# Eight-core oscillator, attention and feed-forward kernel: weight loads issued on another wait, two weight products placed elsewhere in TensorE's order, one combination by VectorE

## The edit

Four things change. SyncE issues the weight loads when the small array has landed, and no longer waits for ct and xf. In the tail, TensorE makes the product of wq2 and wk2 right behind the transposes of xn (bank 7), in place of a filler, and ScalarE evicts it before the first exp; the product for spread is made behind the second attention's scores (bank 1), and ScalarE evicts it behind the copies of ext2. In the residual of the second half, VectorE combines curb and less into comb, so that one product with id_four stands for two, and the first half's sum is finished before the second half's coupling products begin. The tile stir shrinks from 128x512 to 128x128 and is read four times over, and the counts of fillers change. The added tile comb and five semaphores are not shown.

```diff
@@ -71,8 +71,8 @@
 P_FROM_1 = -P_SHIFT * (1.0 - EPS_P * STEP / 2 * BETA) * SHARE / P_TIMES
 CORNER = math.sqrt(DT / (12.0 * UNIT_C * COARSE))
 
-WARM = [7, 1, 3, 1]
-WARM_TAIL = [0, 1, 1, 1, 1, 1, 1, 3, 1, 1]
+WARM = [8, 1, 3, 2]
+WARM_TAIL = [0, 0, 1, 1, 1, 1, 1, 2, 1, 1]
 GUESS_DECAY = 0.25
 STAGES = 4
 
@@ -129,7 +129,7 @@
         ones = sb("ones", [P, 1])
         mid_ones, mid_less, mid_t = [sb(n, [P, M + 1]) for n in ("mid_ones", "mid_less", "mid_t")]
         keep_p = sb("keep_p", [P, NC, M + 2])
-        stir = sb("stir", [P, BANK], F16)
+        stir = sb("stir", [P, P], F16)
         next_p = sb("next_p", [P, T])
         first = sb("first", [P, T])
         fine_bias, coarse_bias, corner_bias = [sb(n, [P, 1]) for n in ("fine_bias", "coarse_bias", "corner_bias")]
@@ -258,15 +259,17 @@
         def keep_warm(to, times):
 
             for _ in range(times):
-                mm(psum[:, to, :], stir[:, 0:P], stir[:, :], start=True, stop=True)
+                mm(psum[:, to, :], stir[:, :], stir[:, None, :].to_broadcast([P, BANK // P, P]), start=True, stop=True)
 
         def tail_pe(pe, s, warm=WARM_TAIL, again=False, last_fold=None):
-            keep_warm(2, warm[0])
             pe.wait_ge(s["xn_done"], 1)
             for c in range(NC):
                 last = nc.tensor.transpose(psum[:, 1 + 5 * c, 0:P], xn[:, c * P:(c + 1) * P], ident[:, :])
             last.then_inc(s["xnt_psum"], 1)
-            keep_warm(2, warm[1])
+            if not again:
+                pe.wait_ge(w2_in, 16 * 3)
+                pe.wait_ge(folded_out, 1)
+                mm(psum[:, 7, 0:P], wq2[:, :], wk2[:, :], start=True, stop=True).then_inc(a2_psum, 1)
 
             pe.wait_ge(s["xnt_dve"], 1)
             pe.wait_ge(s["xnt_act"], 1)
@@ -278,7 +281,7 @@
                 last.then_inc(s["z_psum"], 1)
             if last_fold is not None:
                 last_fold()
-            keep_warm(7, warm[2])
+            keep_warm(6, warm[2])
             pe.wait_ge(s["z_dve"], 1)
             pe.wait_ge(s["z_act"], 1)
             for k in range(NC):
@@ -288,21 +291,16 @@
             for k in range(NC):
                 last = mm(psum[:, 4, 0:N], xnt[:, k, :], wvo[:, k, :], start=(k == 0), stop=(k == NC - 1))
             last.then_inc(s["vo_psum"], 1)
-            if not again:
-                pe.wait_ge(w2_in, 16 * 3)
-                mm(psum[:, 0, 0:P], wq2[:, :], wk2[:, :], start=True, stop=True).then_inc(folded, 1)
-                pe.wait_ge(sel_done, 2)
-                mm(psum[:, 0, P:2 * P], sel[:, :], wo2_sb[:, :], start=True, stop=True).then_inc(folded, 1)
-            keep_warm(7, warm[3])
+            keep_warm(6, warm[3])
             pe.wait_ge(s["ex_done"], 1)
             nc.tensor.transpose(psum[:, 6, 0:T], ex[:, :], ident[:, :]).then_inc(s["ext_psum"], 1)
-            keep_warm(7, warm[4])
+            keep_warm(1, warm[4])
             pe.wait_ge(s["ext_done"], 1)
             pe.wait_ge(s["vo_done"], 1)
+            pe.wait_ge(a2_done, 1)
             mm(psum[:, 7, 0:N], ext[:, :], vo[:, :], start=True, stop=True).then_inc(s["o_psum"], 1)
             keep_warm(5, warm[5])
 
-            pe.wait_ge(folded_out, 4)
             pe.wait_ge(s["x1_done"], 1)
             mm(psum[:, 0, 0:N], a2[:, :], x1[:, :], start=True, stop=True).then_inc(s["z2_psum"], 1)
             for c in range(NC):
@@ -313,6 +311,10 @@
             pe.wait_ge(s["x1h_done"], 1)
             for c in range(NC):
                 mm(psum[:, 2 + c, 0:N], z2[:, c * P:(c + 1) * P], x1h[:, :], start=True, stop=True).then_inc(s["s2_psum"], 1)
+            pe.wait_ge(s["v2_done"], 1)
+            if not again:
+                pe.wait_ge(sel_done, 2)
+                mm(psum[:, 1, P:2 * P], sel[:, :], wo2_sb[:, :], start=True, stop=True).then_inc(carried_psum, 1)
             keep_warm(7, warm[7])
             for c in range(NC):
                 pe.wait_ge(s["ex2_done"], c + 1)
@@ -320,7 +322,6 @@
                     last = nc.tensor.transpose(psum[:, 4 + c, k * P:(k + 1) * P], ex2[:, c, k * P:(k + 1) * P], ident[:, :])
                 last.then_inc(s["ext2_psum"], 1)
                 keep_warm(7, warm[8])
-            pe.wait_ge(s["v2_done"], 1)
             for c in range(NC):
                 pe.wait_ge(s["ext2_done"], c + 1)
                 for k in range(NC):
@@ -359,6 +360,7 @@
                 weigh_at_once()
             else:
                 weigh(0)
+                pe.wait_ge(carried_done, 1)
                 weigh(1)
             pe.wait_ge(s["weighed_act"], 1)
             if again:
@@ -375,9 +377,9 @@
                               stop=(n == len(GATED_OF) - 1 and j == HALF // P - 1))
             last.then_inc(s["y_psum"], 1)
 
-        def fold_out(act, folds, to, of, scale=1.0):
+        def fold_out(act, folds, to, of):
             act.wait_ge(folded, folds)
-            nc.scalar.activation(to, of, ACT.Copy, scale=scale).then_inc(folded_out, 1)
+            nc.scalar.activation(to, of, ACT.Copy).then_inc(folded_out, 1)
 
         def tail_act(act, s, again=False):
 
@@ -398,13 +400,12 @@
             nc.scalar.activation(z[:, 1, :], psum[:, 3, 0:T], ACT.Copy).then_inc(s["z_act"], 1)
             if not again:
                 fold_out(act, 4, wvo[:, :, :].rearrange("p c n -> p (c n)"), psum[:, 0, :])
+                act.wait_ge(a2_psum, 1)
+                nc.scalar.activation(a2[:, :], psum[:, 7, 0:P], ACT.Copy, scale=DK ** -0.5).then_inc(a2_done, 1)
             act.wait_ge(s["nmax_done"], 1)
             nc.scalar.activation(ex[:, :], sm[:, :], ACT.Exp, bias=nmax[:, :], accum_out=rsum[:, :]).then_inc(s["ex_done"], 1)
             act.wait_ge(s["vo_psum"], 1)
             nc.scalar.activation(vo[:, :], psum[:, 4, 0:N], ACT.Copy).then_inc(s["vo_done"], 1)
-            if not again:
-                fold_out(act, 6, a2[:, :], psum[:, 0, 0:P], DK ** -0.5)
-                fold_out(act, 6, spread[:, :], psum[:, 0, P:2 * P])
             act.wait_ge(s["z2_psum"], 1)
             nc.scalar.activation(z2[:, :], psum[:, 0, 0:N], ACT.Copy).then_inc(s["z2_done"], 1)
             act.wait_ge(s["v2_psum"], 1)
@@ -417,6 +418,9 @@
             for c in range(NC):
                 act.wait_ge(s["ext2_psum"], c + 1)
                 nc.scalar.activation(ext2[:, c, :], psum[:, 4 + c, 0:N], ACT.Copy).then_inc(s["ext2_done"], 1)
+            if not again:
+                act.wait_ge(carried_psum, 1)
+                nc.scalar.activation(spread[:, :], psum[:, 1, P:2 * P], ACT.Copy).then_inc(carried_done, 1)
             nc.scalar.preload_act_table_set("silu_and_others")
             act.wait_ge(s["weighed_psum"], 1)
             nc.scalar.activation(weighed[:, 0, :], psum[:, WEIGHED_BANK[0], 0:HALF], ACT.Copy).then_inc(s["weighed_act"], 1)
@@ -507,8 +512,7 @@
         def _(sp):
             sp.dma_start(small[:, :], small_in).then_inc(s["cond_in"], 16)
             sp.dma_start(ct[:, :, :], coupling_t).then_inc(s["ct_in"], 16)
-            sp.wait_ge(s["ct_in"], 16)
-            sp.wait_ge(s["xf_in"], 16)
+            sp.wait_ge(s["cond_in"], 16)
             for dst, src in ((wqt, wq_t), (wkt, wk_t)):
                 sp.dma_start(dst[:, :, :], src).then_inc(s["qk_in"], 16)
             for dst, src in ((wvt, wv_t), (wo_sb, wo)):
@@ -737,6 +741,10 @@
                 dve.wait_ge(s["q_sum_done"], c + 1)
                 stt(out=curb[:, c, :], in0=both_sq[:, c, :], scalar=2.0 * SUM_TO - 6.0, in1=q_sum[:, c, :], op0=ALU.add,
                     op1=ALU.mult).then_inc(s["curb_done"], 1)
+            dve.wait_ge(s["curb_done"], NC)
+            dve.wait_ge(s["less_done"], NC)
+            stt(out=comb[:, :], in0=curb[:, 1, :], scalar=-1.0 / (48.0 * UNIT_F), in1=less[:, 1, :], op0=ALU.mult,
+                op1=ALU.add).then_inc(s["comb_done"], 1)
             for c in range(NC):
                 dve.wait_ge(s["grow_done"], c + 1)
                 dve.wait_ge(s["res_psum"], c + 1)
@@ -826,36 +834,38 @@
                 pe.wait_ge(s["q_done"], c + 1)
                 mm(psum[:, 2 + 2 * c, 0:P], q_end[:, c, 0:T], ident[:, :], start=True, stop=True).then_inc(s["q_tok_psum"], 1)
 
-            def stepped(m):
-                pe.wait_ge(s["less_done"], m + 1)
-                mm(psum[:, 5 + m, 0:T], id_four[:, :], less[:, m, :], start=False, stop=False)
+            def cornered(m):
                 mm(psum[:, 5 + m, 0:T], diag[:, ONE, :], held(corner[:, m, :]), start=False, stop=False)
 
             def coupled(k, m):
                 mm(psum[:, 5 + m, 0:T], ct[:, k, m * P:(m + 1) * P], th[:, k, :], start=False, stop=False)
 
-            def slowed_and_curbed(m):
+            def slowed(m):
                 pe.wait_ge(s["q_tok_done"], m + 1)
                 mm(psum[:, 5 + m, 0:T], q_tok[:, m * P:(m + 1) * P], m3[:, :], start=False, stop=False)
-                pe.wait_ge(s["curb_done"], m + 1)
-                mm(psum[:, 5 + m, 0:T], id_curb[:, :], curb[:, m, :], start=False, stop=True).then_inc(s["res_psum"], 1)
 
             to_token_major(0)
```

(24 more changed lines are left out.)

## The program it belongs to

```python
# 1. an oscillator of 256 cells is stepped over T=128 steps by RK4; q, p start at cond
def _derivative(q, p, drive, coupling, bias):
    i_couple = jnp.tanh(q) @ coupling.T
    dq = q - q ** 3 / 3.0 - p + drive + i_couple + bias
    dp = EPSILON * (q + ALPHA - BETA * p)
    return (dq, dp)
# its trace of q, [B, 128, 256], goes on
# 2. layernorm, causal attention with one head of 256, output projection, residual
x = x + attn(trace, qkv, o_proj, gamma, beta)
# 3. attention over the 256 features, Wq[1], Wk[1], Wv[1] of 128 x 8, mask = cond
q = xt @ Wq[1]; k = xt @ Wk[1]; v = xt @ Wv[1]
scores = jnp.einsum('bqd,bkd->bqk', q, k) / sqrt(8)
attn = softmax(scores * hmask + (1.0 - hmask) * -1e+30) * vmask
out = jnp.tile(attn @ v, (1, 1, 16)) @ Wo
# 4. feed-forward with 1024 inner features, residual
h = silu(gate) * up            # [gate, up] = out @ w_gate_up.T
x = x + h @ w_down.T
```

## The kernel as it stood

| | before |
|---|---|
| time, median of 3 runs | 44.54 us (44.1 to 44.86) |
| the profiled execution's own time | 44.3 us |
| its span, slowest core | 42.6 us (cores 0 to 7: 40.8, 41.3, 40.6, 41.2, 41.1, 42.6, 40.8, 42.6) |
| TensorE busy | 35.2 us, 83% of the span |
| VectorE, ScalarE, GpSimd busy | 21.0, 20.0, 8.4 us |
| the chain that ended last | TensorE 58%, VectorE 15%, DMA 10%, ScalarE 6%, issue 5% |
| coupling matrix ct, from issue to landing | 4.1 us; it lands at 5.33 us |
| issue of the first weight load (wqt) | 5.34 us, after ct and xf had landed |
| small array lands | 2.3 us after its issue at 0.75 us |
| first attention's exp (ex), end on ScalarE | 23.96 us |

### Its profile

One profiled execution on the slowest core, in us unless ns is written; L12 is line 12 of the kernel. 1 busy time (PEld: TensorE's weight loads), 2 busy tenths in 40 slices (PEclk: granted clock), 3 DMA queues, 4 the chain that ended last, 5 costly groups with the idle time before them and its releaser, 6 DMA issues.

```text
span 42.6 us, 749 instructions; the slowest of 8 cores (40.6 to 42.6 us)
## 1 busy us (share of the span) xinstructions
PE 35.2 (83%) x233; PEld 23.6 (55%) x233; DVE 21.0 (49%) x93; ACT 20.0 (47%) x60; POOL 8.4 (20%) x30
## 2 busy tenths in 40 slices
PE   0699959999899959997799987799698996899510
PEld 0232339881599837762777542772385755888100
DVE  1999387508996768466725033508311034900340
ACT  0985098910799600077153740042988218970000
POOL 4685701220599700002400000000000000000000
PEclk9999999999999999999999999999999999999999
DMA  0096306996859989989960000000000000000012
GB/s 0 20 192 33 133 0 156 387 314 175 171 149 333 356 262 361 385 277 338 346 246 23 0 0 0 0 0 0 0 0 0 0 0 0 8 15 0 0 53 70
DMA packets 1908, 5.11 MB, mean 120 GB/s; under 512 B 352, under 2 KB 1008, under 8 KB 1648
## 3 DMA queue, kind: packets, MB, share of 16 engines
q1 hardware_dynamic: 1760, 4.93, 39.7%
q10 hardware_dynamic: 144, 0.13, 0.9%
HBM read 4.93 MB, written 0.13 MB: 119 GB/s over the span
## 4 chain that ended last, share of the span: by engine, by line
PE 58%; DVE 15%; DMA 10%; ACT 6%; issue 5%; SPq 1%; DVEq 0%
DMA ct<-in_coupling_t 10%; PE psum L374 9%; PE psum L343 5%; PE psum L261 4%; PE psum L835 3%; PE psum L277 3%; PE psum L289 3%; PE psum L809 2%; PE psum L787 2%; PE psum L327 2%; PE psum L813 2%; PE psum L320 2%; PE psum L302 2%; PE psum L351 2%; PE psum L307 2%
## 5 line engine op out<-in xcount | busy, mean ns | idle before, releaser
L261 PE MATMUL psum<-stir 128*128 128x512 f16 x24 | 9.9, 499 | 1.5 <-DVE stir L648 1.5
L261 PEld LDWEIGHTS psum<-stir 128*128 128x128 f16 x24 | 3.0, 127 | 3.6 <-issue 1.6
L374 PE MATMUL psum<-w_dn,hid 128*128 128x256 f32 x16 | 3.7, 384 | 0.4 <-DVE hid L488 0.4
L374 PEld LDWEIGHTS psum<-w_dn,hid 128*128 128x128 f32 x16 | 3.0, 190 | 1.0 <-issue 0.6
L787 PE MATMUL psum<-wkt,wqt 128*128 128x256 f32 x8 | 2.3, 393 | 0.0
L343 PE MATMUL psum<-w_gu,head 128*32 128x256 f32 x32 | 1.9, 381 | 0.2 <-DVE head L478 0.2
L387 ACT ACTIVATE log_var<-mv,ln_eps 128x1 f32<-128x1 f32 x1 | 0.3, 295 | 3.8 <-DVE mv L432 3.8
L787 PE MATMUL psum<-wo_sb,wvt 128*128 128x256 f32 x8 | 2.1, 379 | 0.0
L491 DVE TENSOR_TENSOR y<-psum,x 128x256 f32<-128x256 f32 x1 | 0.4, 424 | 2.9 <-PE psum L374 2.9
L575 ACT ACT_TABLE_LOAD x1 | 1.3, 1283 | 1.2 <-PEq L1036 1.2
L426 ACT ACTIVATE sg<-psum 128x256 f32<-128x256 f32 x4 | 1.3, 381 | 1.1 <-PE psum L351 1.1
(11 more groups left out here) (211 smaller groups left out, 84.9 us busy)
## 6 DMA issues: line engine op xcount, KB each, us to landing
w_gu<-in_w_gate_up_t SPq DMA_DIRECT2D x1, 2048.0 KB, 11.3
w_dn<-in_w_down_t SPq DMA_DIRECT2D x1, 1024.0 KB, 14.2
ct<-in_coupling_t SPq DMA_DIRECT2D x1, 256.0 KB, 4.1
wqt<-in_wq_t SPq DMA_DIRECT2D x1, 256.0 KB, 3.0
wkt<-in_wk_t SPq DMA_DIRECT2D x1, 256.0 KB, 3.5
wvt<-in_wv_t SPq DMA_DIRECT2D x1, 256.0 KB, 3.8
wo_sb<-in_wo SPq DMA_DIRECT2D x1, 256.0 KB, 5.9
xf<-in_x_feat ACTq DMA_DIRECT2D x1, 128.0 KB, 2.5
```

What stands on the lines that cost most here:

```text
L261: mm(psum[:, to, :], stir[:, 0:P], stir[:, :], start=True, stop=True)
L374: last = mm(psum[:, Y_BANK, 0:N], hid[:, at, :], w_dn[:, at, :], start=(n == 0 and j == 0), stop=(n == len(GATED_OF) - 1 and j == HALF // ...
```

## Expected

The prediction took the chain of waits as the bound, TensorE limiting the tail, with its clock's ramp beside it: 44.5 - 0.8 - 0.2 = 43.5, less about 0.4 for the clock, gives 43.1 us, range 42.1 to 44.1.

## Timing with the edit

New time over old: 0.9625, so faster.

| | before | after |
|---|---|---|
| time, median | 44.51 us of 4 runs (44.1 to 44.86) | 42.7 us of 4 runs (42.5 to 42.95) |
| ratio, 95% interval | | 0.9625, 0.9534 to 0.9715 |
| the profiled execution's own time | 44.3 us | 42.95 us |
| span of its slowest core | 42.6 us | 40.9 us |
| spans of cores 0 to 7 | 40.6 to 42.6 us | 40.2 to 40.9 us |

By the ratio the kernel is 3.75% faster. An execution in which all four cores of a die show a lower granted clock is taken as disturbed and left out of ratios, but the long cores of the kernel before (42.6 us) show 1.000, so their length is the kernel's own and its medians are given over all its runs.

The account below looks back on a forecast made before the run.

Parts of the forecast that it names:

- The tail, forecast 0.8 us: Behind the vo product, TensorE limits; moving two products of 0.41 and 0.42 us into its waits takes about 0.8 us off.
- The silu table load, said to slip by 0.3 us: In the tail on ScalarE: the load slips by about 0.3 us and should still end before the first weigh half.
- The middle, forecast 0.2 us: Before VectorE's first radd, 0.31 us idle holds the 0.29 us combination; the second radd starts earlier, giving about 0.2 us.
- the end of the first dq scan: In the middle on VectorE: the second radd, started at 14.43 us, is then bounded by this scan's end at 14.18 us.
- The clock, forecast 0.4 us: At the start: if TensorE's clock rises earlier on every core, the slowest gains up to 1.3 us; about 0.4 counted.
- the gap ahead of the cp product roughly halves: At the start: earlier fillers and one more before that product roughly halve TensorE's 0.51 us idle time on slow cores.
- The weights' issue, forecast to bring nothing: At the start: weights land long before use either way, so their earlier issue brings nothing by itself.
- The delay of ct by 1 us or more: At the start: weights' packets delay the coupling matrix, widening the low-clock gap; time 45.5 us; chance of slower 0.05.

## Looking back

### Why the prediction was right in its total and wrong in two of its parts

The forecast was 43.1 us in a range of 42.1 to 44.1 us; the time is 42.7 us.

**What made the kernel faster.** Two causes carry nearly all of it. TensorE's clock is now at its 2.4 GHz level on every core when it runs the three fillers ahead of the q_end scan (0.81 us, where two cores of the kernel before took 1.32 and 1.34 us), and the tail is 0.77 us shorter. With the tail's part alone the kernel took 43.81 us against 44.39 us, and with everything but the start's part 43.84 us against 44.39 us; with the start's part alone it took 43.58 us against 44.39 us. The middle is worth 0.1 us in the traces and can't be seen in the times, as 43.81 us with the tail alone and 43.84 us with everything but the start are the same. The medians of the two parts alone, 0.58 and 0.81 us under the kernel before, add up to less than the 1.81 us of the whole, and with the start and the early issue together (0.99 us under its own kernel before) there are still 0.24 us missing, of which the middle is 0.1; in the traces, stretch by stretch, nothing is missing: 0.81 us up to the q_end scan, 0.11 us to layernorm and 0.77 us behind it are the 1.7 us by which the slowest core is shorter.

**The tail, forecast 0.8 us: right.** The forecast took the second attention's product (0.41 us) and spread's product (0.42 us) off the chain ahead of the transpose of ex. From layernorm to the end all eight cores went from 23.62 to 22.85 us, and the same 0.77 us stands in the trace of the kernel with the tail's part alone. Between the vo product and ext the chain lost 0.70 us and not 0.83 us, since the transpose now waits for ScalarE's exp; the rest came back at the start of the second attention's z, which begins 0.54 us instead of 0.63 us after x1's instruction. The silu table load, said to slip by 0.3 us without harm, ended 0.75 us ahead of its first use (0.92 us before).

**The middle, forecast 0.2 us: right mechanism, too large.** The forecast put the combination of 0.29 us into 0.31 us of VectorE's idle time and bounded the second radd by the end of the first dq scan. Both are so in the trace. But the stretch from the q_end scan to the second radd went from 4.26 to 4.13 us, and to layernorm only from 7.46 to 7.35 us. The mis-sized term is the scan: it took 0.57 us instead of the 0.43 us that it had taken before. Why it takes longer in its new place was not tried. VectorE no longer waits before either radd, so it is the limit there, and TensorE's saved product is worth nothing more.

**The clock, forecast 0.4 us as less than half a chance of 1.3 us: the early rise right, its size and one step on the way wrong.** The forecast treated the earlier rise as a chance, and its 0.4 us is even less than a third of the 1.3 us. The rise is close to certain: in the profiled executions of the four kernels with the whole new start, the changed one among them, all 32 cores ran the three fillers in 0.81 us; in those of the three kernels with the old start 5 of 24 cores took 1.22 to 1.49 us. Five of 24 sounds rare, but the time is that of the slowest of eight: with the old start in the changed kernel, all four executions had a core of 41.8 us or more, with the new start none over 40.9 us, and six of seven executions of the kernel before on that chip had a core of 42.5 us or more. So a loss that one core in five has is paid nearly every time, and the term had to be weighed by whether any core has it, not by one core's odds. It measured 1.1 us (43.84 us less 42.7 us), and 0.81 us at the q_end scan in the profiled executions. The new start is no guarantee: with the weights held back and the whole new start, one of five executions took 44.49 us, with a single core of 42.7 us at a mean granted clock of 0.96; it was not traced. The step by which the forecast reached the early rise, that the gap ahead of the cp product roughly halves, did not hold on the slowest core: its idle time was 0.49 us, after 0.51 us on the slowest core before, since the coupling matrix landed 0.44 us later. The clock was up by 7.23 us all the same.

**Which part of the start.** The second filler in front of the cp product (the first product that uses cp, behind the wait for the coupling matrix) carries most of it. Taken away alone, with the small stir and the eight fillers left, the kernel took 43.75 us (ratio 0.978, 0.974 to 0.983, instead of 0.9625), 0.8 us less gain than with it, and every one of ten executions had a core of 41.7 us or more. The second filler without the small stir was not run. On the slowest core of the traced execution the clock had been high before 4.6 us, then TensorE was idle for 1.59 us while the coupling matrix was on its way, and the granted clock was 0.53 from 8 to 11 us. In seven of the ten executions, though, the slowest core has a mean granted clock of 1.0, as the cores whose clock rises late have, so the fall is the rarer course. The forecast had told only of the clock that rises late (fillers of 512 columns in 0.43 us until past 10 us, with 0.51 us of idle time ahead of the cp product); that it can rise and fall again, it had not told. The Trainium skill, page "TensorE: Matmul & The Clock Gate", section "Part 1: The HAM clock gate (the "warmup" mystery)", states that the array runs at 1.2 GHz until activity releases its clock to 2.4 GHz, and that the moment moves from run to run because the monitor does not start with the kernel. By that, cores with one and the same program may differ, and the trace agrees: in one execution of the kernel before, core 3 ran the three fillers in 0.81 us and core 7 in 1.34 us, with idle times of 0.71 and 0.51 us ahead of the cp product. The longer idle time stands on the faster core, so its length alone does not decide.

**The weights' issue, forecast to bring nothing: true for the time, incomplete as to why.** With the weights held back again, and all else as changed, five runs had a median of 42.65 us against 42.7 us. But it is not without effect: with only the start changed, three of eight cores waited 0.9 to 1.5 us for hm, a load at the end of the same order of issues that VectorE awaits ahead of layernorm, and the profiled execution took 44.13 us. With the early issue added, no core waited, though the time (0.99 us under its own kernel before, instead of 0.81 us) is too near to tell a gain. The forecast had looked at the weights' own use and had missed the smaller load behind them in the queue. The delay of ct by 1 us or more, named as the way to 45.5 us, did not come; the latest ct landed at 5.79 us instead of 5.35 us in the profiled executions, and whether the early issue caused these 0.4 us stays open. The latest ct of an execution landed at 5.56 to 5.90 us in four traces with the early issue and at 5.35 to 5.53 us in four with the weights held back, which speaks for a small delay; but four are few, as ct lands anywhere between 3.9 and 5.9 us from core to core.

### What to carry to other kernels

When the time is that of the slowest of many cores, compare the cores of one execution first: a loss of 1.3 us that two cores of eight have is the time of the kernel, and the chain of one core doesn't tell it from work. In this kernel a filler was worth most right in front of a product that waits for a load, even though it delays the cores whose load came early (their cp product starts at 5.74 us instead of 5.33 us, at no cost to the slowest). After a gain upstream, look at every load that is awaited downstream, the small ones behind the large ones too: their landing does not move with the work (hm landed up to 8.2 us after its issue).

### What the runs showed of the hardware

The granted clock of the records was 1.0 in the windows of cores 5 and 7 of the kernel before in which 512 columns took 0.43 us, the 1.2 GHz level; it showed 0.53 from 8 to 11 us on the core whose clock had risen and fallen again. In these traces a clock that has not risen yet is seen in the durations and not in that column. The coupling matrix, 256 KB issued at 1.19 us on every core, landed at 3.9 to 4.2 us on some cores and at 5.1 to 5.9 us on others of the same execution, and which cores these are changes from execution to execution.
